# Bias rows loaded on all partitions, and other TensorE work ahead of the first tile

## The chip, the cores and the metric

The kernel runs on one core of a Trainium2 chip. The metric is the device time of one execution in microseconds (us), the median of three runs. The engines are TensorE (PE in the rows; its weight loads are PEld), VectorE (DVE), ScalarE (ACT), GpSimd (POOL) and SyncE (SP, which issues the loads and stores).

## What is computed

One layer over x of 8 sequences, 2048 positions and 512 channels, 16384 rows in all. A gated recurrence with a residual and a layer norm is followed by a linear layer given by its weights in the frequency domain, with a residual and a layer norm again.

```python
xn = (x - mu) / jnp.sqrt(var + LN_EPS) * ln_gamma + ln_beta
delta = jax.nn.sigmoid(jnp.einsum('btd,ds->bts', xn, w_delta) + b_delta)
B_t = jnp.einsum('btd,ds->bts', xn, w_in) + b_in
gate = jax.nn.sigmoid(jnp.einsum('btd,de->bte', xn, w_gate) + b_gate)
# h_t = tanh(h_{t-1} * delta_t @ A + B_t)
y = jnp.swapaxes(jnp.einsum('tbs,se->tbe', hs, C), 0, 1) * gate
return y + x
...
x = _layernorm(x + attn(x))
x = _layernorm(x + real(ifft(fft(x) @ w)) + bias)
```

The layer norm's beta reaches the products as a bias: beta times the gate weights plus `b_gate` is the gate bias, beta times the projection weights plus `b_delta` and `b_in` the bias of the projections.

## The kernel before

The rows are cut into 128 tiles of 128 rows (16 octets of 8). The kernel makes two passes over them with a scan between. In the first pass each tile is normalised (VectorE, with GpSimd for the reciprocal root), transposed by TensorE, split into a high and a low f16 half (ScalarE `hi`, VectorE `low_half`), multiplied by the gate weights and the projection weights (each in f16 halves too), and the gate logits are formed by VectorE (`gate_logits`, L921) and turned into a gate by ScalarE. The scan runs over the recurrence, and the second pass forms the outputs and the linear layer.

Each engine has its own program, written out by hand in slots. In a slot of number n the engines work on neighbouring tiles: VectorE, say, takes the statistics of tile n+3, normalises tile n+2, makes the low half of tile n+1 and the gate logits of tile n-1. Semaphores tie the programs together, every engine works strictly in the order of its program, and the first eight tiles and the last are unrolled, with the preparations between their slots.

The preparations are what the change touches. The gate weights `wg_raw` and the projection weights must be scaled to a power of two before they are split into halves. For this VectorE takes their largest values by partition: `row_max` for the gate weights (two instructions, L760), times gamma (L767), and `amax` (L733) for these and for `wp_fold`, the projection weights times gamma (L763). TensorE then sums these maxima over the partitions with a product with ones (`sum_maxima`, L1117), VectorE makes the scale from the sum (L738 and the rows after it), ScalarE the high halves of the gate weights (`wg_hi`, L469) and VectorE the low ones (`wg_lo`, L781). The products of the first tile wait for these.

The biases are made by f32 products on TensorE. For the gate, `gate_bias_products` multiplies `beta_rep` (beta, spread by ScalarE, L435) with the raw gate weights in four products (L1134), and a fifth (L1135) of a row of ones with the bias row, loaded to one partition, adds `b_gate`. The sum over the maxima stands between the second and the third of the four. `other_bias_products` follows the products of the first tile: a product that spreads the FFN bias over all partitions (L1140), and eight products of one column each (L1143) for the biases of the projections, from `wp_rep`, which VectorE copies out of the small weights (L784) after the split of the gate weights. VectorE reads the three results out of their banks (L792, L796, L798) in the slots of tile 1.

Of the loads, the x tiles, the gate weights and the tables of the Fourier transform go through SP's queue, in the order of the program. The small weights (gamma, beta, projections), the constants, the bias rows and A and C go through ScalarE's.

## Time and profile before

| what | us |
|---|---|
| median of 3 runs | 955.33 (955.02 to 956.43) |
| the profiled execution | 954.58 |
| its span | 952.8 |
| TensorE busy | 919.6 |
| VectorE busy | 755.5 |
| ScalarE busy | 561.2 |
| GpSimd busy | 515.0 |

The profile is of one execution. Its span runs from the first to the last recorded instruction, and 1.8 us lie around it. A busy TensorE isn't TensorE at its peak, as the ends of its matmuls are modelled and overlapped. The timeline gives the start and the duration of each instruction or of a run of like instructions; where one starts before the one ahead of it has ended, the distance of the starts is what it takes of the engine's time. An f32 product shows as two instructions.

### The profile page before, as it was taken

To read this page: it belongs to the slowest core of one execution; us is meant where nothing else is said; L and a number is where in the kernel's file an instruction comes from. 1 tells how busy PE (TensorE), PEld (TensorE's weight loads), DVE (VectorE), ACT (ScalarE), POOL (GpSimd) and SP (SyncE) were. 2 spreads that over 40 slices of the span, in tenths; PEclk is the share of its full clock that TensorE was granted. 3 is DMA by queue.
4 is the path that set the end of the run, shared out by engine and by line. 5 is a ranking of instruction groups with operands and counts; after the bars stand their busy time and mean duration, and the time that the engine had idled before them with its cause. 6 is when DMAs were issued, how large, how long until landed. Compare 5 with 4: busy or idle time off the path is not lost.

```text
span 952.8 us, 19703 instructions
## 1 busy us (share of the span) xinstructions
PE 919.6 (97%) x5748; PEld 513.0 (54%) x5748; DVE 755.5 (79%) x1616; ACT 561.2 (59%) x1047; POOL 515.0 (54%) x1313
## 2 busy tenths in 40 slices
PE   6999999999999999999989999999999999999996
PEld 3555555555555555556775555454545454545453
DVE  6988788887888878888578887878787878787874
ACT  2533333333333333345474788888888888888887
POOL 1422222222222222232217888888888888888884
PEclk9999999999999999999999999999999999999999
DMA  9444455444554445532406576676766666767653
GB/s 328 137 141 146 156 176 176 137 149 155 176 176 137 147 157 176 176 133 93 174 1 174 179 248 233 223 244 223 235 222 240 224 238 221 238 225 239 223 176 133
DMA packets 89483, 175.84 MB, mean 185 GB/s; under 512 B 3057, under 2 KB 5361, under 8 KB 89458
## 3 DMA queue, kind: packets, MB, share of 16 engines
q1 hardware_dynamic: 89024, 175.00, 55.0%
q10 hardware_dynamic: 434, 0.54, 0.2%
q8 instruction: 12, 0.20, 0.1%
q14 instruction: 13, 0.11, 0.0%
HBM read 106.45 MB, written 67.11 MB: 182 GB/s over the span
## 4 chain that ended last, share of the span: by engine, by line
PE 48%; POOL 34%; issue 8%; DVE 5%; ACT 1%; DMA 1%; POOLq 1%; DVEq 0%
POOL x_sb L676 12%; PE bank L1164 12%; PE bank L1167 12%; PE bank L1165 12%; POOL rstd L634 7%; PE bank L1154 6%; POOL rnorm L700 4%; POOL scaled_mean L683 2%; POOL veps L632 2%; PE bank L1209 2%; PE bank L1188 1%; POOL lift_bias L686 1%; POOL rstd L702 1%; POOL nbias L704 1%; PE bank L1191 1%
## 5 line engine op out<-in xcount | busy, mean ns | idle before, releaser
L913 DVE SCALAR_TENSOR_TENSOR lo_sb<-bank,hi_sb 128x512 f16<-128x512 f32 x256 | 176.7, 690 | 84.0 <-ACT hi_sb L443 65.0
L443 ACT ACTIVATE hi_sb<-bank 128x512 f16<-128x512 f32 x128 | 76.4, 597 | 263.8 <-PE bank L1154 263.8
L632 POOL TENSOR_TENSOR veps<-mv,c_eps 128x1 f32<-128x1 f32 x256 | 49.4, 193 | 315.3 <-DVE mv L894 315.3
L1164 PE MATMUL bank<-z_sb,hi_sb 128*128 128x512 f16 x512 | 193.8, 379 | 9.3 <-DVE w_ring L1085 8.2
L1164 PE MATMUL bank<-wg_hi,hi_sb 128*128 128x512 f16 x512 | 194.0, 379 | 1.6 <-ACT hi_sb L443 0.8
L1165 PE MATMUL bank<-wg_lo,hi_sb 128*128 128x512 f16 x512 | 194.0, 379 | 0.0
L1165 PE MATMUL bank<-z_sb,hi_sb 128*128 128x512 f16 x512 | 193.9, 379 | 0.0
L676 POOL TENSOR_TENSOR x_sb<-x_sb,gate_sb 128x512 f32<-128x512 f32 x128 | 163.5, 1277 | 12.1 <-DVE gate_sb L1073 11.3
L1154 PE MATMUL bank<-cst,norm_sb 128*128 128x128 f32 x1024 | 158.7, 278 | 10.0 <-DVE norm_sb L907 8.2
L634 POOL TENSOR_TENSOR rstd<-veps,c_half 128x1 f32<-128x1 f32 x256 | 139.6, 545 | 20.1
L1079 DVE BATCH_NORM_STATS2 bn<-x_sb 128x6 f32<-128x512 f32 x128 | 88.5, 691 | 67.7 <-POOL x_sb L676 67.6
L1154 PEld LDWEIGHTS bank<-cst,norm_sb 128*128 128x128 f32 x1024 | 117.8, 141 | 36.1 <-issue 8.9
L1167 PE MATMUL bank<-z_sb,lo_sb 128*128 128x512 f16 x512 | 131.4, 379 | 0.0
L1167 PE MATMUL bank<-wg_hi,lo_sb 128*128 128x512 f16 x512 | 131.4, 379 | 0.0
L595 ACT ACTIVATE gsum_sb<-w_ring,negmu 128x512 f32<-128x512 f32 x128 | 92.1, 719 | 34.3 <-POOL negmu L691 33.8
L602 ACT ACTIVATE out_sb<-w_ring,nbias,rstd 128x512 f32<-128x512 f32 x127 | 102.5, 807 | 13.7 <-POOL nbias L704 13.2
L587 ACT ACTIVATE norm_sb<-x_sb,lift_bias,rstd 128x512 f32<-128x512 f32 x128 | 102.7, 803 | 0.0
L1085 DVE SCALAR_TENSOR_TENSOR w_ring<-bank,unscale,norm_sb 128x512 f32<-128x512 f32 x128 | 94.9, 742 | 2.4 <-PE bank L1167 2.4
L579 ACT ACTIVATE hi_sb<-bank 128x512 f16<-128x512 f32 x128 | 75.2, 588 | 35.9 <-PE bank L1154 35.6
L921 DVE SCALAR_TENSOR_TENSOR gsum_sb<-bank,unscale,gbias_sb 128x512 f32<-128x512 f32 x128 | 94.9, 742 | 0.1
L1073 DVE SCALAR_TENSOR_TENSOR gate_sb<-bank,unscale,gate_sb 128x512 f32<-128x512 f32 x128 | 92.1, 719 | 0.3 <-PE bank L1308 0.3
L901 DVE BATCH_NORM_STATS2 bn<-x_sb 128x6 f32<-128x512 f32 x128 | 87.5, 683 | 4.8 <-DMA x_sb<-x 4.3
(158 smaller groups left out, 1215.9 us busy)
## 6 DMA issues: line engine op xcount, KB each, us to landing
x_sb<-x SPq DMA_DIRECT2D x63, 1024.0 KB, 6.9
gate_dram<-gate_sb SPq DMA_DIRECT2D x32, 1024.0 KB, 5.4
gate_sb<-gate_dram SPq DMA_DIRECT2D x32, 1024.0 KB, 5.3
out<-out_sb SPq DMA_DIRECT2D x31, 1024.0 KB, 5.3
h_rep<-fourier_constants SPq DMA_DIRECT2D x2, 514.0 KB, 12.8
x_sb<-x SPq DMA_DIRECT2D x2, 512.0 KB, 6.5
w_ring<-w_gate SPq DMA_DIRECT2D x2, 512.0 KB, 6.3
w_re_sb<-w_freq_real SPq DMA_DIRECT2D x1, 1024.0 KB, 12.2
```

The source lines that it names most:

```text
L587: nc.scalar.activation(norm_sb[:, k % 4], x_sb[:, k // 4, k % 4], ACT.Identity, bias=lift_bias[:, k % 4:k % 4 + 1], scale=rstd[:, k % 4:k ...
L595: nc.scalar.activation(gsum_sb[:, k % 2], w_ring[:, k], ACT.Square, bias=negmu[:, k:k + 1], accum_out=vsum[:, k:k + 1]).then_inc(s_sq, 1)
L602: nc.scalar.activation(out_sb[:, k // 4, k % 4], w_ring[:, k], ACT.Identity, bias=nbias2[:, k:k + 1], scale=rstd2[:, k:k + 1]).then_inc(s_ ...
L634: pool.tensor_tensor(rstd[:, c], veps[:, c], c_half[:, 0:1], ALU.pow).then_inc(rstd_ready, 1)
L676: pool.tensor_tensor(x_sb[:, k // 4, k % 4], x_sb[:, k // 4, k % 4], gate_sb[:, k // 4, k % 4], ALU.add).then_inc(s_v, 1)
L913: nc.vector.scalar_tensor_tensor(lo_sb[:, k % 2].rearrange("p t r -> p (t r)"), ps_t[k % 2][:], ROW_SCALE, hi_sb[:, k % 2].rearrange("p t ...
L921: nc.vector.scalar_tensor_tensor(gsum_sb[:, k % 2], ps_g[k % 2][:], unscale[:, 0:1], gbias_sb[:], ALU.mult, ALU.add).then_inc(s_gsum, 1)
L1085: nc.vector.scalar_tensor_tensor(w_ring[:, k], ps_g[k % 2][:], unscale[:, 3:4], norm_sb[:, k % 4], ALU.mult, ALU.add, accum_out=wsum[:, k: ...
L1154: last = nc.tensor.transpose(ps_t[k % 2][:, t * P:(t + 1) * P], norm_sb[:, k % 4, t * P:(t + 1) * P], ident)
L1164: nc.tensor.matmul(dst, hi_sb[:, k % 2, t], w_hi[:, t], start=(t == 0), stop=False)
L1165: nc.tensor.matmul(dst, hi_sb[:, k % 2, t], w_lo[:, t], start=False, stop=False)
L1167: last = nc.tensor.matmul(dst, lo_sb[:, k % 2, t], w_hi[:, t], start=False, stop=(t == KT - 1))
```

## The change

The bias rows come from the host on all 128 partitions, are loaded in two transfers through SP's queue, and VectorE adds the gate's row itself and scales the FFN's row from the loaded tile; the two products that did this (L1135, L1140) are gone. The transfer of A and C moves from ScalarE's queue to SP's. The copies for the projection biases, the fold of the projection weights and their maximum move on VectorE ahead of the first tile's statistics, and the eight products for the projection biases move on TensorE ahead of the first tile's transposes. Ahead of these, TensorE runs ten f32 products of ones with ones (128 columns) into a bank that nobody reads.

```diff
+WARM_PRODUCTS = 10
...
-        bias_row = sb("bias_row", [1, 2, D])
+        bias_rep = sb("bias_rep", [P, 2, D])
...
             sp.dma_start(x_sb[:, 0, 2:4], x_v[0, 0][:, 2:4]).then_inc(s_xl[0], 16)
+            sp.dma_start(bias_rep[:, 0], bias_rows[:, 0]).then_inc(s_brow[0], 16)
             load_x(0, 1, s_xl)
+            sp.dma_start(a_c_sb[:], a_and_c).then_inc(s_a_c, 16)
+            sp.dma_start(bias_rep[:, 1], bias_rows[:, 1]).then_inc(s_brow[1], 16)
...
-            act.dma_start(bias_row[:], bias_rows).then_inc(s_brow, 16)
...
-            act.dma_start(a_c_sb[:], a_and_c).then_inc(s_a_c, 16)
...
+            def prepare_projections():
+
+                dve.wait_ge(s_small, 16)
+                for a in range(2):
+                    last = nc.vector.tensor_copy(
+                        wp_rep[:, a], wp_raw[:, :, a * STATE:(a + 1) * STATE]
+                        .rearrange("p t (o s) -> p t o s", o=1).to_broadcast([P, KT, BATCH, STATE]))
+                last.then_inc(s_wprep, 1)
+                wait_own(nc.vector.tensor_tensor(
+                    wp_fold[:], wp_raw, gamma_sb.rearrange("p (t o) -> p t o", o=1)
+                    .to_broadcast([P, KT, 2 * STATE]), ALU.mult))
+                largest(1, wp_fold[:].rearrange("p t n -> p (t n)"))
...
-                wait_own(nc.vector.tensor_copy(gbias_sb[:], bank[7][:]))
+                dve.wait_ge(s_brow[0], 16)
+                wait_own(nc.vector.tensor_tensor(gbias_sb[:], bank[7][:], bias_rep[:, 0], ALU.add))
...
-                dve.wait_ge(s_bias_mm, 2)
-                wait_own(nc.vector.tensor_scalar(fbias_sb[:], bank[6][:], 1.0 / (LIFT * D),
+                dve.wait_ge(s_brow[1], 16)
+                wait_own(nc.vector.tensor_scalar(fbias_sb[:], bias_rep[:, 1], 1.0 / (LIFT * D),
                                                  None, ALU.mult))
+                dve.wait_ge(s_zbias_mm, 1)
...
+                if isinstance(n, int) and n == -3:
+                    prepare_projections()
...
+            def raise_clock():
+                pe.wait_ge(s_ones, 1)
+                for i in range(WARM_PRODUCTS):
+                    nc.tensor.matmul(bank[6][:, 0:P], ones_sb[:], ones_sb[:], start=True, stop=True)
...
+            raise_clock()
+            projection_bias_products()
             pe.wait_ge(s_cst, 16)
...
-                if isinstance(n, int) and n == 0:
-                    other_bias_products()
```

TensorE's program from its start to the transposes of the second tile, before (L1154 are transposes, L1134 and L1135 the gate bias, L1117 the sum of the maxima):

```order
L1154 MATMUL bank<-cst,norm_sb 128x128 x4
L1134 MATMUL bank<-w_ring,beta_rep 128x512 x2
L1117 MATMUL bank<-amax,ones_sb 128x2
L1134 MATMUL bank<-w_ring,beta_rep 128x512 x2
L1135 MATMUL bank<-bias_row,ones_sb 128x512
L1154 MATMUL bank<-cst,norm_sb 128x128 x4
```

and the same stretch of TensorE's program after the change (L1148 are the products of ones, L1154 those of the projection biases, L1165 the transposes, L1141 the gate bias, L1125 the sum of the maxima):

```order
L1148 MATMUL bank<-ones_sb 128x128 x10
L1154 MATMUL bank<-small_sb,wp_rep 128x1 x8
L1165 MATMUL bank<-cst,norm_sb 128x128 x4
L1141 MATMUL bank<-w_ring,beta_rep 128x512 x2
L1125 MATMUL bank<-amax,ones_sb 128x2
L1141 MATMUL bank<-w_ring,beta_rep 128x512 x2
L1165 MATMUL bank<-cst,norm_sb 128x128 x4
```

Eighteen products stand ahead of the first transposes, and the one from the bias row has gone. On TensorE between the last products of the first tile and the first of the second, before:

```order
L1191 MATMUL bank<-wp_halves,lo_sb 128x32 x4
L1140 MATMUL bank<-bias_row,ones_sb 128x512
L1143 MATMUL bank<-small_sb,wp_rep 128x1 x8
L1154 MATMUL bank<-cst,norm_sb 128x128 x4
L1164 MATMUL bank<-wg_hi,hi_sb 128x512
```

After the change the transposes of the third tile (L1165) follow the first tile's products at once, with nothing between the two. On VectorE from its start to the maxima, before:

```order
L901 BN_STATS bn<-x_sb 128x6
L894 BN_AGGR mv<-bn 128x2
L901 BN_STATS bn<-x_sb 128x6
L907 TENSOR_SCALAR norm_sb<-x_sb,mv,rstd 128x512
L894 BN_AGGR mv<-bn 128x2
L760 TENSOR_REDUCE row_max<-w_ring 128x2
L763 TENSOR_TENSOR wp_fold<-small_sb 128x128
L760 TENSOR_REDUCE row_max<-w_ring 128x2
L767 TENSOR_TENSOR row_max_g<-row_max,small_sb 128x4
L733 TENSOR_REDUCE amax<-wp_fold 128x1
L733 TENSOR_REDUCE amax<-row_max_g 128x1
```

and the same stretch of VectorE's program after it:

```order
L738 COPY wp_rep<-small_sb 128x512 x2
L742 TENSOR_TENSOR wp_fold<-small_sb 128x128
L748 TENSOR_REDUCE amax<-wp_fold 128x1
L907 BN_STATS bn<-x_sb 128x6
L900 BN_AGGR mv<-bn 128x2
L907 BN_STATS bn<-x_sb 128x6
L913 TENSOR_SCALAR norm_sb<-x_sb,mv,rstd 128x512
L900 BN_AGGR mv<-bn 128x2
L774 TENSOR_REDUCE row_max<-w_ring 128x2 x2
L777 TENSOR_TENSOR row_max_g<-row_max,small_sb 128x4
L748 TENSOR_REDUCE amax<-row_max_g 128x1
```

The copies, the fold and its maximum have moved ahead of the first statistics, out of the row between the first norm and the maxima and out of the place behind the split of the gate weights.

## Rows read from the trace of the kernel before

**Rows 1.** TensorE's waits, 0 to 445 us: total, times, longest.

```profile
PE bank L1154 <- DVE norm_sb L907: 8.2, 1, 8.2
...
PE bank L1164 <- DVE gsum_sb L921: 0.6, 1, 0.6
```

**Rows 2.** Busy time by stretch: length, engines (instructions), clock, DMA share, GB/s.

```profile
24.46:55.38 30.92, 29.30 (x216) 16.36 (x214) 29.48 (x70) 16.13 (x31) 13.74 (x24) 1.00 0.37 127
55.38:440.00 384.62, 384.62 (x2819) 218.68 (x2817) 313.45 (x637) 145.96 (x288) 94.54 (x236) 1.00 0.47 155
```

**Rows 3.** Timeline of VectorE: start, duration, instruction, idle before and its releaser.

```profile
0.84 0.17 DVE L729 MEMSET ones_sb<- 128x128 f32 x1 [0.84 <-PEq L1385]
...
5.47 0.70 DVE L901 BATCH_NORM_STATS2 bn<-x_sb 128x6 f32<-128x512 f32 x1 [4.33 <-DMA x_sb<-x]
...
9.12 0.28 DVE L763 TENSOR_TENSOR wp_fold<-small_sb 128x128 f32<-128x128 f32 x1
...
10.76 0.29 DVE L733 TENSOR_REDUCE amax<-wp_fold 128x1 f32<-128x128 f32 x1
10.97 0.14 DVE L733 TENSOR_REDUCE amax<-row_max_g 128x1 f32<-128x4 f32 x1
...
12.91 0.16 DVE L738 TENSOR_SCALAR amax_pos<-bank 128x2 f32<-128x2 f32 x1 [0.75 <-PE bank L1117]
...
17.39 0.76 DVE L784 COPY wp_rep<-small_sb 128x512 f32<-128x512 f32 x2
18.06 0.69 DVE L901 BATCH_NORM_STATS2 bn<-x_sb 128x6 f32<-128x512 f32 x1
...
19.96 0.55 DVE L907 TENSOR_SCALAR norm_sb<-x_sb,mv,rstd 128x512 f32<-128x512 f32 x1 [0.41 <-POOL rstd L634]
...
23.85 0.69 DVE L913 SCALAR_TENSOR_TENSOR lo_sb<-bank,hi_sb 128x512 f16<-128x512 f32 x1 [0.48 <-ACT hi_sb L443]
24.46 0.74 DVE L921 SCALAR_TENSOR_TENSOR gsum_sb<-bank,unscale,gbias_sb 128x512 f32<-128x512 f32 x1
25.12 0.68 DVE L796 TENSOR_SCALAR fbias_sb<-bank 128x512 f32<-128x512 f32 x1
```

**Rows 4.** Timeline of TensorE, same columns.

```profile
8.16 1.08 PE L1154 MATMUL bank<-cst,norm_sb 128*128 128x128 f32 x4 [8.16 <-DVE norm_sb L907]
9.04 3.62 PE L1134 MATMUL bank<-w_ring,beta_rep 128*128 128x512 f32 x4
12.46 0.42 PE L1117 MATMUL bank<-amax,ones_sb 128*128 128x2 f32 x2
12.74 2.59 PE L1134 MATMUL bank<-w_ring,beta_rep 128*128 128x512 f32 x4
...
19.69 1.12 PE L1140 MATMUL bank<-bias_row,ones_sb 1*128 1x512 f32 x2
20.74 1.95 PE L1143 MATMUL bank<-small_sb,wp_rep 128*128 128x1 f32 x16
22.55 0.63 PE L1154 MATMUL bank<-cst,norm_sb 128*128 128x128 f32 x4
23.02 0.38 PE L1164 MATMUL bank<-wg_hi,hi_sb 128*128 128x512 f16 x1
```

**Rows 5.** Timeline of ScalarE, same columns.

```profile
4.39 0.40 ACT L435 ACTIVATE beta_rep<-ones_sb,small_sb 128x128 f32<-128x128 f32 x1 [1.21 <-DMA small_sb<-small_weights]
...
23.22 0.60 ACT L443 ACTIVATE hi_sb<-bank 128x512 f16<-128x512 f32 x1 [5.62 <-PE bank L1154]
...
34.39 1.06 ACT L484 ACTIVATE h_sb<-w_re_sb 128x1024 f32<-128x1024 f32 x1
```

**Rows 6.** Timeline of TensorE, the last gate instruction alone, from a short window.

```profile
14.73 0.59 PE L1134 MATMUL bank<-w_ring,beta_rep 128*128 128x512 f32 x1
```

**Rows 7.** All transfers, 0 to 40 us, one number for each us.

```profile
GB/s 0 20 63 275 390 388 414 397 401 376 396 383 389 389 385 393 385 377 354 351 347 352 348 287 98 205 406 375 10 0 8 0 0 0 0 0 0 0 45 387
```

**Rows 8.** Timeline of TensorE's weight loads, one at the lower clock.

```profile
9.90 0.33 PEld L1134 LDWEIGHTS bank<-w_ring,beta_rep 128*128 128x128 f32 x1 [0.52 <-issue]
```

More of the change, by code:

```diff
@@ L211, in build @@
         s_xfirst = sem("first_tiles_loaded")
-        s_brow = sem("bias_rows_loaded")
+        s_brow = [sem(f"bias_rows_loaded{i}") for i in range(2)]
+        s_zbias_mm = sem("projection_bias_products")
         s_zbias = sem("biases_ready")
@@ L754, in prepare_gate_weights @@
             def prepare_gate_weights():
-                dve.wait_ge(s_small, 16)
                 for i in range(2):
@@ L761, in prepare_gate_weights @@
                                                    apply_absolute_value=True)
-                    if i == 0:
-                        nc.vector.tensor_tensor(
-                            wp_fold[:], wp_raw, gamma_sb.rearrange("p (t o) -> p t o", o=1)
-                            .to_broadcast([P, KT, 2 * STATE]), ALU.mult)
                 wait_own(last)
                 wait_own(nc.vector.tensor_tensor(row_max_g[:], row_max[:], gamma_sb, ALU.mult))
-                largest(1, wp_fold[:].rearrange("p t n -> p (t n)"))
                 largest(0, row_max_g[:]).then_inc(s_amax, 1)
@@ L782, in prepare_gate_weights @@
                                                    wg_hi[:, t], ALU.mult, ALU.subtract).then_inc(s_wready, 1)
-                for a in range(2):
-                    last = nc.vector.tensor_copy(
-                        wp_rep[:, a], wp_raw[:, :, a * STATE:(a + 1) * STATE]
-                        .rearrange("p t (o s) -> p t o s", o=1).to_broadcast([P, KT, BATCH, STATE]))
-                last.then_inc(s_wprep, 1)
             def prepare_gate_bias():
@@ L1127, in gate_bias_products @@
                 pe.wait_ge(s_brep, 1)
-                pe.wait_ge(s_brow, 16)
                 for t in range(KT):
@@ L1133, in gate_bias_products, with projection_bias_products @@
                         sum_maxima(0)
-                    nc.tensor.matmul(bank[7][:], beta_rep[:, t], wg_raw[:, t], start=(t == 0), stop=False)
-                nc.tensor.matmul(bank[7][:], ones_sb[0:1, :], bias_row[0:1, 0, :], start=False,
-                                 stop=True).then_inc(s_bias_mm, 1)
-            def other_bias_products():
+                    last = nc.tensor.matmul(bank[7][:], beta_rep[:, t], wg_raw[:, t], start=(t == 0),
+                                            stop=(t == KT - 1))
+                last.then_inc(s_bias_mm, 1)
+            def raise_clock():
+                pe.wait_ge(s_ones, 1)
+                for i in range(WARM_PRODUCTS):
+                    nc.tensor.matmul(bank[6][:, 0:P], ones_sb[:], ones_sb[:], start=True, stop=True)
+            def projection_bias_products():
                 pe.wait_ge(s_wprep, 1)
-                nc.tensor.matmul(bank[6][:], ones_sb[0:1, :], bias_row[0:1, 1, :], start=True, stop=True)
                 for a in range(2):
@@ L1145, in other_bias_products @@
                                                 beta_sb[:, t:t + 1], start=(t == 0), stop=(t == KT - 1))
-                last.then_inc(s_bias_mm, 1)
+                last.then_inc(s_zbias_mm, 1)
             def transpose(n, k, norm_done, hi_done, lo_done, t_done):
@@ L1393 @@
                                   axis=1),
-        "bias_rows": np.stack([a["attn_b_gate"], a["ffn_bias"]])[None],
+        "bias_rows": np.tile(np.stack([a["attn_b_gate"], a["ffn_bias"]])[None], (P, 1, 1)),
         "w_gate": np.ascontiguousarray(a["attn_w_gate"]),
```

## The prediction

> **What bounds the kernel now.** I read the times of TensorE's waits first, then the sums by stretch, then the timeline of each engine over the first 30 us, because the change touches only the start. In the first pass, up to 445 us, TensorE (PE) waits 8.2 us for the first normalised tile, and after that for VectorE only once, 0.6 us, in the row L1164 at 51.73 [rows 1]. From 55.38 to 440 it is busy for 384.62 of 384.62 us [rows 2]: in that stretch nothing but TensorE sets the pace, so whatever moves its entry into the stretch moves the rest of the run by as much. The scan and the second pass start from semaphores of the first and carry no clock time of their own.
>
> What sets that entry is VectorE (DVE), not TensorE. Between 24.46 and 55.38 VectorE works 29.48 of 30.92 us [rows 2], and the last wait of TensorE there, 0.62 us before the products at 51.73, ends with the gate logits of VectorE, L921 [rows 1]. So the question is how much earlier VectorE gets through the first 25 us. Its rows [rows 3] show where it loses time there: it starts on x at 5.47; 0.75 us before L738, waiting for TensorE's sum of the maxima; 0.67 us on the copies L784 (17.39 to the next start at 18.06); 0.48 us before the third low half at 23.85, waiting for ScalarE's high half, which starts at 23.22 [rows 5].
>
> Why TensorE is late both times stands in its own rows [rows 4]. The gate products L1134 start at 9.04; the four instructions of the first two take until 12.46, 0.855 us each, although the maxima are ready at 11.11 [rows 3]. With starts 0.855 apart the fourth begins at 11.61; it ends at 12.66 (9.04 + 3.62) and so lasts 1.05 us, while the one at 14.73 lasts 0.59 [rows 6]: the first runs at 1.2 GHz, the second at 2.4. The granted clock in the sums by stretch reads 1.00 and does not show this [rows 2]; the durations do. Of the second four, from 12.74, three take 1.99 us, to 14.73; slow they would take 2.57, fast 1.28, so the clock rose some 1.4 us into them, near 14.1, after TensorE had worked without a gap since 8.16, some 6 us. The second lateness is work in the way: the products L1140 and L1143 run from 19.69, and the transposes of the third tile follow only at 22.55, though its norm was ready at 20.51 (19.96 + 0.55) [rows 3, 4].
>
> **The change part by part,** as VectorE sees it.
>
> (a) The projection work moves ahead of the first tile. VectorE is idle for 4.33 us before 5.47 [rows 3]; the small weights are there at 4.39, when ScalarE starts on them [rows 5]. Two copies take 0.67, the fold L763 0.28 and 0.03 for its own semaphore, the maximum L733 0.21 to the next start: 4.39 + 1.19 = 5.58. The first statistics slip by 0.11 us. In return the maximum (0.29, but 0.21 from 10.76 to 10.97) and the fold at 9.12 (0.28, so 0.20 by the same overlap) leave the row between norm and maxima. Net 0.30 us earlier; the low half of the first tile then ends at 11.86 instead of 12.16 (12.91 - 0.75).
>
> (b) The wait of 0.75 us before L738. TensorE starts on the products of ones when the ones are written, about 1.1 (the memset L729 ends at 1.01 [rows 3]). An f32 product is two instructions (L1134 shows eight for four), and at the low clock 128 columns go at 0.22 us per instruction (four transposes in 0.88, 8.16 to 9.04 [rows 4]): 20 x 0.22 = 4.4 us, to 5.5. The 16 instructions of L1143 can start at 5.1, with the copies done, so they follow on. If the clock rises after as long a stretch of work as before, that is near 7.1; by then 7 of the 16 are done at 0.22, the other 9 go at 0.12 (1.95 us for 16 [rows 4]), and TensorE is free at about 8.1, just ahead of the first transposes, 8.16 + 0.11. Then transposes (0.47, as from 22.55 to 23.02, instead of 0.88), four gate instructions at half of 0.855, 1.71, and the sum of the maxima could start at 10.5; it waits for VectorE's maxima at 10.8 and is done by 11.3, while VectorE is busy until 11.86. The wait goes; I leave 0.03 of it. Gain 0.72. What is late next is VectorE itself.
>
> (c) The copies L784 leave the stretch behind the split of the gate weights: 0.67 us earlier for the second pair of statistics (18.06).
>
> (d) The gate bias is now an add of a bank and a tile in place of a copy of a bank. L796, which reads a bank alone, takes 0.68, and L921, which reads a bank and a tile, 0.74 [rows 3]. Loss 0.06; bounds 0 and 0.1.
>
> (e) L1140 and L1143 no longer stand before the third tile's transposes. By the rows above, the first products end near 18.1 (they follow the splits, each 0.67 apart, the last about 16.4), the norm is ready at 18.9, transposes and high half are done at 20.2, and VectorE asks for it at 21.8. The 0.48 us go.
>
> (f) The FFN bias is read from a tile instead of a bank. Before: 0.68 us. The copy L784 of the same size, tile to tile, takes 0.42 (0.76 for two that overlap), the norm L907, the same operation on a tile of the same size, 0.55 [rows 3]. Bounds 0 and 0.26; I take the norm's, because it is the same operation: 0.13. The Trainium skill, "VectorE: DVE Perf Modes", section "Why PSUM operands drop a tier", says that f32 read from a bank goes at the single rate, while its tier table gives a one-source f32 operation on SBUF the double one. The copy L784 agrees (0.42 against the 0.68 of L796), the norm at 0.55 only in part; by the page this term would be 0.26 and the sum 2.37.
>
> The loads cost nothing that I can find. The two bias tiles add 0.52 MB to SP's queue, 1.4 us at its 380 GB/s [rows 7], and the transfer of A and C changes queue. What stands behind them are the second four tiles, wanted by VectorE shortly before the low half at 23.85, and the Fourier tables, wanted by ScalarE at 34.39 [rows 5], about 32 after the change; the queue ran dry at about 24 [rows 7] and would at 25.4. ScalarE loses two issues while it waits anyway. Without that cover it would cost up to 1.4 us.
>
> Sum: 0.30 + 0.72 + 0.67 - 0.06 + 0.48 + 0.13 = 2.24 us. All of it reaches 51.73, since VectorE is busy for nearly all of the time from 24.46 on [rows 2], and TensorE, whose products of the second tile move from 23.02 [rows 4] to about 19.7, by more than the sum, still waits for VectorE at that point. The profiled execution took 954.58 (span 952.8) and would take 952.3; the median of the runs is 0.75 above it, and 955.33 - 2.24 gives **953.1**.
>
> **The rivals.** B, **the clock stays low.** If TensorE is not yet at 2.4 GHz for the gate products, the sum of the maxima comes 0.11 us later than before instead of earlier. Then (a) and (b) together are -0.11, the rest stays: -0.11 + 0.67 - 0.06 + 0.48 + 0.13 = 1.11, that is 954.2. If L1143 also runs at the low clock to its end, 5.5 + 16 x 0.22 = 9.0, the first transposes are 0.7 us later still: 0.4 left, 954.9. For it speaks that the 6 us are one reading of one execution; against it that a rise up to 2 us later than 7.1 would still cost little, since the sum of the maxima has over 1 us to spare, and that L1143 at 20.74 did not slow what came after it (transposes in 0.63 [rows 4]). The Trainium skill, "TensorE: Matmul & The Clock Gate", section "What's actually happening", says that the moment of the rise varies from run to run; no run here shows how far, and it speaks for B in some of the runs.
>
> C, **the gain is eaten on the way.** VectorE leads, but something behind it does not follow: the Fourier tables late for ScalarE, or the loop entered at another phase. TensorE's and VectorE's rows give about 6 us of slack for the tables, so I give it little: 955.3.
>
> D, **slower.** The preparation outlasts the wait that it fills. If each product of ones cannot load its weights beside the product before it, an instruction takes 0.33 (a load at the low clock [rows 8]) + 0.27 = 0.6 us: ten until 7.1, ten more at 0.3, then 1.95 for L1143, and the first transposes start at 12.05. The maxima's sum is then ready for L738 at 12.05 + 0.47 + 1.71 + 0.45 = 14.7, 1.8 us later than before, against 1.22 from (c) to (f): 0.6 us lost, 955.9. It decides from the point where TensorE comes free after 11.5. Against it: the loads of L1134 lie wholly beside its products, and the transposes go at 0.22 each, load included.
>
> **How the numbers follow.** Forecast 0.67, B 0.22, C 0.06, D 0.05. About 0.2% (1.9 us, so 953.4) is what a measurement of this kernel can tell from no change. The forecast's own range, by the bounds of (d) and (f) and the runs' scatter, is 952.2 to 953.9; three quarters and a little more of it lie under 953.4: 0.53. The rest of it, B, C and most of D are within: 0.44. Slower by more than 0.2% would take D at twice its price: 0.03. The range that holds 8 in 10 reaches from 952.0 into B: 954.8.
>
> **What would show it.** In the changed profile: the gate instructions at about 0.43 us pitch and 0.6 each from the first one on (B if 1.06); L738's counterpart at about 11.9 with no idle time for TensorE; the first statistics at 5.6; the second pair of statistics at 16.4; the third tile's low half at 21.8 with no wait for ScalarE; the FFN bias at 0.55; TensorE's last wait, for the gate logits, at 49.5 instead of 51.73. The prediction is wrong if TensorE is still in L1143 at 9, if VectorE waits for the sum of the maxima, or if the products from 49.5 on do not run as tightly as before.

## The result, and the profile after

| kernel | median, us | lowest to highest | runs |
|---|---|---|---|
| before | 954.89 | 954.24 to 956.43 | 22 |
| changed | 953.37 | 951.57 to 954.94 | 22 |

The ratio is 0.9982, with a 95% interval of 0.9975 to 0.9988: 1.7 us faster, 0.18%, just inside the 0.2% that the prediction had called the limit of a measurement. The two medians lie 1.52 us apart. The runs of the changed kernel spread over 3.4 us, those of the kernel before over 2.2. The profiled execution took 952.73 (span 950.9). One run below of the bias rows alone (1357.08 us, granted clock 0.66) and one of the kernel before beside it (1066.92, 0.85) fell into a slow state and are left out of every figure.

TensorE's waits up to 60 us in the changed kernel answer to [rows 1]:

```profile
PE bank L1165 <- DVE norm_sb L913: 1.8, 2, 1.1
...
PE bank L1175 <- DVE gsum_sb L927: 0.6, 1, 0.6
```

The wait of 8.2 us for the first norm is filled, and the last wait, for the gate logits, is still 0.6: VectorE still sets TensorE's entry into the busy stretch. Its timeline, answering to [rows 3] and ending with the logits on which that last wait ends (before: 50.84, with TensorE's wait of [rows 1] behind it):

```profile
4.93 0.76 DVE L738 COPY wp_rep<-small_sb 128x512 f32<-128x512 f32 x2 [3.79 <-DMA small_sb<-small_weights]
...
6.13 0.68 DVE L907 BATCH_NORM_STATS2 bn<-x_sb 128x6 f32<-128x512 f32 x1
...
11.21 0.16 DVE L748 TENSOR_REDUCE amax<-row_max_g 128x1 f32<-128x4 f32 x1
...
12.79 0.16 DVE L753 TENSOR_SCALAR amax_pos<-bank 128x2 f32<-128x2 f32 x1 [0.36 <-PE bank L1125]
...
17.27 0.69 DVE L907 BATCH_NORM_STATS2 bn<-x_sb 128x6 f32<-128x512 f32 x1
...
20.49 0.69 DVE L797 TENSOR_TENSOR gbias_sb<-bank,bias_rep 128x512 f32<-128x512 f32 x1
...
22.50 0.66 DVE L919 SCALAR_TENSOR_TENSOR lo_sb<-bank,hi_sb 128x512 f16<-128x512 f32 x1
...
23.73 0.42 DVE L801 TENSOR_SCALAR fbias_sb<-bias_rep 128x512 f32<-128x512 f32 x1
...
49.18 0.74 DVE L927 SCALAR_TENSOR_TENSOR gsum_sb<-bank,unscale,gbias_sb 128x512 f32<-128x512 f32 x1
```

Set beside before, VectorE is 0.66 us late at the first statistics (6.13 for 5.47), 0.24 late at the maxima (11.21 for 10.97), 0.12 early when it has the sum of the maxima (12.79 for 12.91), 0.79 early at the second statistics (17.27 for 18.06), 1.35 at the third low half (22.50 for 23.85) and 1.66 at the logits. Nearly the whole gain is made between 12.8 and 24.2; what the first 12 us were to bring is missing. TensorE's timeline, answering to [rows 4], tells why:

```profile
1.06 4.37 PE L1148 MATMUL bank<-ones_sb 128*128 128x128 f32 x20 [1.06 <-DVE ones_sb L731]
5.75 1.95 PE L1154 MATMUL bank<-small_sb,wp_rep 128*128 128x1 f32 x16 [0.32 <-DVE wp_rep L738]
8.81 1.09 PE L1165 MATMUL bank<-cst,norm_sb 128*128 128x128 f32 x4 [1.12 <-DVE norm_sb L913]
9.69 2.95 PE L1141 MATMUL bank<-w_ring,beta_rep 128*128 128x512 f32 x4
12.47 0.28 PE L1125 MATMUL bank<-amax,ones_sb 128*128 128x2 f32 x2
```

The ones take 4.37 us; where the clock stays low to their end they take 4.64 (second profile, below). Their starts lie 0.21 us apart and only the last two 0.19 and 0.11, so the clock rose near 5.0, in the last of them. The projection products go at the high clock (1.95 us, as in [rows 4]). But the transposes take 1.09 us, as they did cold, that is at the low clock, in [rows 4] (1.08), and the first gate products start slow. The sums by stretch (length, engines, granted clock, DMA share, GB/s) show the clock falling back in between, from 8.4 to about 11.8 us:

```profile
5.00:8.00 3.00, 2.37 (x20) 2.09 (x18) 2.53 (x7) 1.21 (x4) 0.74 (x2) 1.00 1.05 401
8.00:8.50 0.50, 0.00 (x0) 0.00 (x0) 0.39 (x1) 0.00 (x0) 0.00 (x0) 0.92 1.05 385
8.50:11.50 3.00, 2.69 (x7) 1.69 (x8) 2.93 (x7) 0.60 (x1) 0.75 (x2) 0.50 1.04 388
```

### The profile page after: what moved, and what is told of

Its sections match the earlier page's. It is cut to its first block, busy times and chain, and to the rows that moved or that the text cites. A ratio compares the mean times of both kernels' runs of the same rounds, so it can differ in the third digit from the quotient of the medians.

```text
span 950.9 us, 19736 instructions
## 1 busy us (share of the span) xinstructions
PE 921.6 (97%) x5764; PEld 515.9 (54%) x5764; DVE 755.1 (79%) x1616; ACT 561.0 (59%) x1047; POOL 515.0 (54%) x1313
## 4 chain that ended last, share of the span: by engine, by line
PE 50%; POOL 31%; issue 8%; DVE 5%; ACT 1%; DMA 1%; POOLq 1%; DVEq 0%; ACTq 0%
PE bank L1175 12%; PE bank L1178 12%; PE bank L1176 12%; POOL x_sb L678 11%; PE bank L1165 7%; POOL rstd L636 6%; POOL rnorm L702 4%; POOL scaled_mean L685 2%; PE bank L1222 2%; POOL veps L634 2%; PE bank L1201 1%; POOL lift_bias L688 1%; POOL rstd L704 1%; PE bank L1204 1%; POOL nbias L706 1%
## 5 line engine op out<-in xcount | busy, mean ns | idle before, releaser
L678 POOL TENSOR_TENSOR x_sb<-x_sb,gate_sb 128x512 f32<-128x512 f32 x128 | 163.4, 1277 | 11.6 <-DVE gate_sb L1081 11.4
L1165 PE MATMUL bank<-cst,norm_sb 128*128 128x128 f32 x1024 | 158.7, 278 | 3.7 <-ACT norm_sb L589 1.9
L1087 DVE BATCH_NORM_STATS2 bn<-x_sb 128x6 f32<-128x512 f32 x128 | 88.5, 691 | 66.8 <-POOL x_sb L678 66.8
L1165 PEld LDWEIGHTS bank<-cst,norm_sb 128*128 128x128 f32 x1024 | 117.8, 141 | 29.7 <-ACT norm_sb L589 2.9
L1093 DVE SCALAR_TENSOR_TENSOR w_ring<-bank,unscale,norm_sb 128x512 f32<-128x512 f32 x128 | 95.0, 742 | 2.4 <-PE bank L1178 2.4
L1175 PEld LDWEIGHTS bank<-z_sb,hi_sb 128*128 128x128 f16 x512 | 49.9, 97 | 73.5 <-issue 26.8
## 6 DMA issues: line engine op xcount, KB each, us to landing
h_rep<-fourier_constants SPq DMA_DIRECT2D x2, 514.0 KB, 12.4
x_sb<-x SPq DMA_DIRECT2D x2, 512.0 KB, 6.0
w_ring<-w_gate SPq DMA_DIRECT2D x2, 512.0 KB, 6.2
```

What stands on the lines that cost most here:

```text
L678: pool.tensor_tensor(x_sb[:, k // 4, k % 4], x_sb[:, k // 4, k % 4], gate_sb[:, k // 4, k % 4], ALU.add).then_inc(s_v, 1)
L1093: nc.vector.scalar_tensor_tensor(w_ring[:, k], ps_g[k % 2][:], unscale[:, 3:4], norm_sb[:, k % 4], ALU.mult, ALU.add, accum_out=wsum[:, k: ...
L1165: last = nc.tensor.transpose(ps_t[k % 2][:, t * P:(t + 1) * P], norm_sb[:, k % 4, t * P:(t + 1) * P], ident)
L1175: nc.tensor.matmul(dst, hi_sb[:, k % 2, t], w_hi[:, t], start=(t == 0), stop=False)
```

## The experiments

Two theories were set up (T1 and T2 below). Theory 1: the missing gain is the clock, which rises with the ones and falls again before the gate products. Theory 2: it is the later first statistics, and the clock hardly matters. Kernels of one group shared a chip and the runs of the kernel before there, with medians of 954.85, 955.58 and 954.59 in the three groups; each ratio is to these runs, and each kernel was profiled in one execution. This table gives, from each kernel's profile in us, when VectorE begins on the small weights (in kernels that keep the copies behind the split: when ScalarE does), the first statistics, the length of the first four gate instructions (3.62 cold, 1.88 at the high clock), VectorE's start after the sum of the maxima with its idle time before it, the second statistics, and the start of the last gate logits that TensorE waits for.

| kernel | small | stats | gate | sum read (idle) | 2nd stats | logits |
|---|---|---|---|---|---|---|
| before | 4.39 | 5.47 | 3.62 | 12.91 (0.75) | 18.06 | 50.84 |
| changed | 4.93 | 6.13 | 2.95 | 12.79 (0.36) | 17.27 | 49.18 |
| changed, again | 4.76 | 5.96 | 3.59 | 13.65 (1.38) | 18.13 | 50.04 |
| no ones | 5.10 | 6.30 | 3.62 | 14.09 (1.49) | 18.57 | 50.48 |
| six ones more behind | 5.16 | 6.36 | 2.04 | 13.32 (0.63) | 17.80 | 49.71 |
| 18 ones, projections behind tile | 5.01 | 6.21 | 1.88 | 12.43 (0) | 16.89 | 48.79 |
| fold later | 5.03 | 5.71 | 3.55 | 12.63 (0.58) | 17.11 | 49.02 |
| before + 18 ones | 4.36 | 5.45 | 1.88 | 12.07 (0) | 17.20 | 50.66 |
| before + bias rows | 5.29 | 5.63 | 3.62 | 13.08 (0.75) | 18.23 | 50.13 |
| 18 ones, behind tile, fold later | 4.66 | 5.34 | 1.88 | 11.61 (0) | 16.07 | 47.98 |
| changed, loads back | 4.34 | 5.54 | 3.62 | 13.51 (0.80) | 17.99 | 49.91 |
| 18 ones, projections ahead | 4.96 | 6.16 | 1.88 | 12.37 (0) | 16.85 | 48.78 |
| ten ones, projections behind tile | 5.08 | 6.28 | 3.62 | 13.72 (1.14) | 18.20 | 50.12 |
| 18 ones, behind, fold later, loads back | 4.27 | 5.32 | 1.88 | 12.75 (0) | 17.22 | 49.15 |

### First group: the clock and the statistics

Without the ones:

```diff
-            raise_clock()
             projection_bias_products()
```

> The changed kernel without its ten products of ones. T1 (the clock: it rises with the products of ones and falls again before the gate products, so that only part of the lower-clock time is saved): the transposes and the first gate instructions all run at 1.2 GHz, the sum of the maxima comes at about 13.1 us after 8.81 + 0.88 + 3.42, VectorE waits about 1.1 us for it instead of 0.36, and the kernel takes 0.5 to 0.8 us more than the changed one, about 954.0. T2 (the start: the later first statistics ate the missing gain and the clock hardly matters): within 0.2 us of the changed kernel, 953.4.

Measured: 953.60 (953.07 to 954.54), ratio 0.9988 (0.9979 to 0.9997). TensorE's timeline:

```profile
5.92 3.57 PE L1154 MATMUL bank<-small_sb,wp_rep 128*128 128x1 f32 x16 [5.92 <-DVE wp_rep L738]
9.35 1.09 PE L1165 MATMUL bank<-cst,norm_sb 128*128 128x128 f32 x4
```

Cold, the 16 one-column instructions take 3.57 us instead of 1.95 and push the transposes to 9.35, where the norm was ready near 8.8. VectorE then waits 1.49 us for the sum. The median lies between the two forecasts and does not part the theories.

Six more ones behind the projection products:

```diff
             projection_bias_products()
+            for i in range(6):
+                nc.tensor.matmul(bank[6][:, 0:P], ones_sb[:], ones_sb[:], start=True, stop=True)
```

> The changed kernel with six more products of ones behind the projection products, so that TensorE works up to the first transposes (1.3 us at 2.4 GHz, 2.6 us at 1.2). T1: the clock does not fall before the gate products, the gate instructions go at 0.43 us each, VectorE's wait of 0.36 us for the sum of the maxima goes, 953.0. T2: no change beyond 0.2 us, 953.4.

Measured: 953.38 (951.84 to 955.91), ratio 0.9987 (0.9977 to 0.9997). The granted clock was at 0.50 from about 8.0 to 11.4 in this profile too, and the six fell into it:

```profile
5.97 1.95 PE L1154 MATMUL bank<-small_sb,wp_rep 128*128 128x1 f32 x16 [0.74 <-DVE wp_rep L738]
7.78 2.70 PE L1185 MATMUL bank<-ones_sb 128*128 128x128 f32 x12
10.27 1.06 PE L1165 MATMUL bank<-cst,norm_sb 128*128 128x128 f32 x4
```

At 0.22 us each they held the transposes back until 10.27, 1.5 us longer. Filling the gap behind the one-column products did not keep the clock in this profile. The time is that of theory 2, but the case it was to test, a clock that stays up, did not come about. The profiled execution took 954.88 in a scatter of 4 us, so it need not stand for the others.

Eighteen ones, and the projection products back behind the first tile:

```diff
-WARM_PRODUCTS = 10
+WARM_PRODUCTS = 18
...
             raise_clock()
-            projection_bias_products()
...
+                if isinstance(n, int) and n == 0:
+                    projection_bias_products()
```

> The changed kernel with 18 products of ones in place of ten and the projection products back behind the products of the first tile (where they cost TensorE 1.95 us between 18.9 and 21, 0.7 of it idle in the changed kernel). T1: TensorE is at 2.4 GHz for the gate products, VectorE's wait of 0.36 us goes, and since the third tile's high half is still ready before VectorE asks for it at 22.5, 953.0. If the projection products in their old place cost again what (e) of the prediction gave them, VectorE waits for the high half and it is 953.4 or more. T2: 953.4.

Measured: 952.32 (951.74 to 953.03), ratio 0.9974 (0.9965 to 0.9984). Its slowest run is faster than the fastest without ones (953.07). TensorE's timeline:

```profile
1.06 5.62 PE L1148 MATMUL bank<-ones_sb 128*128 128x128 f32 x36 [1.06 <-DVE ones_sb L731]
8.89 0.63 PE L1165 MATMUL bank<-cst,norm_sb 128*128 128x128 f32 x4 [2.21 <-DVE norm_sb L913]
9.36 1.88 PE L1141 MATMUL bank<-w_ring,beta_rep 128*128 128x512 f32 x4
```

The clock is up at the transposes despite 2.21 us of idle time ahead of them, and VectorE reads the sum at 12.43 without a wait, 1.66 us ahead of the kernel without ones. The medians differ by 1.28 us. The two kernels differ also in the place of the projection products; in the third group eighteen ones with these ahead read the sum at 12.37, so it is the ones that bring the sum forward. Theory 2, in its half that the clock hardly matters, falls.

The fold and its maximum moved into the wait for the first reciprocal root:

```diff
                 last.then_inc(s_wprep, 1)
+
+            def fold_projections():
                 wait_own(nc.vector.tensor_tensor(
...
+                if isinstance(n, int) and n == -2:
+                    fold_projections()
```

> The changed kernel with the fold of the projection weights and its maximum moved on VectorE from ahead of the first statistics into the 0.51 us in which VectorE waits for GpSimd's first reciprocal root. T1 and T2: the first statistics start at about 5.6 instead of 6.13 and everything behind them up to the second pair of statistics is 0.4 to 0.5 us earlier, 952.9. If the start of the statistics is set by x and not by VectorE, nothing moves, 953.4.

Measured: 952.38 (951.75 to 953.51), ratio 0.9976 (0.9966 to 0.9985). The statistics start at 5.71 and the logits gain another 0.16 us over the changed kernel's first profile, although the clock was low from about 9.0 to 12.4. So the late start costs too, by this profile: the maxima come at 10.84, 0.37 us earlier than in the changed kernel, of which the slow gate products leave 0.16 at the sum. The intervals of the two kernels' times overlap and do not show it.

### Second group: single parts, and both mends together

The kernel before with nothing but eighteen ones:

```diff
+            pe.wait_ge(s_ones, 1)
+            for i in range(18):
+                nc.tensor.matmul(bank[6][:, 0:P], ones_sb[:], ones_sb[:], start=True, stop=True)
             pe.wait_ge(s_cst, 16)
```

> The kernel before with 18 products of ones ahead of TensorE's first transposes and nothing else of the change. T1 (the clock, held by products of ones up to the gate products): gate instructions at 0.43 us each, the wait of 0.75 us before the scales goes, and with TensorE earlier most of the 0.48 us before the third low half, too: 1.15 us less than before, about 953.7. T2 (the clock hardly matters): 954.9. Its loads are those of before, so it also tells when the small weights land with them: 4.4 us as in the profile of before, against 4.9 to 5.2 in the profiles of the changed kernel and its variants.

Measured: 955.18 (954.00 to 955.54), ratio 0.9991 (0.9982 to 1.0). Theory 1's 953.7 was missed, though the gate instructions took 1.88. VectorE leads before by 0.84 us at the sum, by 0.86 at the second statistics and by 1.42 at the FFN bias (23.70 for 25.12), yet by only 0.18 at the logits. The cause starts here, on TensorE, with the clock in the sums by stretch:

```profile
19.33 1.95 PE L1143 MATMUL bank<-small_sb,wp_rep 128*128 128x1 f32 x16
21.14 0.63 PE L1154 MATMUL bank<-cst,norm_sb 128*128 128x128 f32 x4
...
22.25 0.63 PE L1164 MATMUL bank<-wg_hi,hi_sb 128*128 128x512 f16 x1
```

```profile
21.00:21.50 0.50, 0.50 (x7) 0.50 (x7) 0.47 (x2) 0.00 (x0) 0.00 (x0) 1.00 1.11 354
21.50:22.00 0.50, 0.50 (x5) 0.34 (x4) 0.46 (x2) 0.19 (x1) 0.00 (x0) 0.81 1.15 360
22.00:22.50 0.50, 0.50 (x3) 0.15 (x1) 0.50 (x3) 0.40 (x1) 0.00 (x0) 0.50 1.02 350
```

The clock fell at about 21.8 and stayed low to 25.2, with TensorE never idle, right behind the product from the bias row and the one-column products. The 0.38 us products of the second tile take 0.63. VectorE loses its lead where it waits for the high halves that come late by it, 1.12 us in all:

```profile
27.40 0.69 DVE L913 SCALAR_TENSOR_TENSOR lo_sb<-bank,hi_sb 128x512 f16<-128x512 f32 x1 [0.46 <-ACT hi_sb L443]
...
30.69 0.69 DVE L913 SCALAR_TENSOR_TENSOR lo_sb<-bank,hi_sb 128x512 f16<-128x512 f32 x1 [0.66 <-ACT hi_sb L443]
```

Seven of the eleven runs, with a mean granted clock of 0.996 or 0.997, took 955.14 to 955.54, and the other four, at 0.998, 954.00 to 954.42, which fits a fall in most runs that costs about 1.2 us; only one was profiled, so this is argued.

The kernel before with the bias rows alone (their loads, the add and the scaling, L1135 and L1140 gone, A and C on SyncE's queue):

```diff
-                nc.tensor.matmul(bank[7][:], ones_sb[0:1, :], bias_row[0:1, 0, :], start=False,
-                                 stop=True).then_inc(s_bias_mm, 1)
...
-                nc.tensor.matmul(bank[6][:], ones_sb[0:1, :], bias_row[0:1, 1, :], start=True, stop=True)
```

> The kernel before with the bias rows loaded on all partitions (through SP's queue, with A and C) and the two products that spread them gone; projection products, copies, fold and clock as before. If (e) and (f) of the prediction hold with the sizes that the changed profile shows: 0.48 to 0.56 for the third tile's high half, 0.26 for the FFN bias, 0.8 us less than before, about 954.1. If the projection products alone still make the high half late, only 0.3, 954.6. And if the small weights land at 4.9 here, the later landing comes with these loads.

Measured: 953.88 (953.24 to 955.35), ratio 0.9982 (0.9973 to 0.9990), as low as that of the whole change. In its profile VectorE gains nothing up to the second statistics (18.23; 0.17 late) and is 0.71 us early at the logits, from the third low half, which no longer waits, and the FFN bias at 0.42. These 0.71 us agree with the 0.8 expected; the 1.70 between the medians does not, and where the other microsecond comes from is open. Its small weights landed at 5.29, and x at 5.63.

Eighteen ones, projection products behind the first tile, fold later (the diffs of both above, together):

> The changed kernel with both edits that brought it down: 18 products of ones with the projection products behind the first tile, and the fold with its maximum in the wait for the first reciprocal root. T1: with the clock held, VectorE no longer waits for the sum of the maxima, so the 0.5 us at the first statistics come through in full on top of the 952.3 of the first edit: 951.8, under both kernels. T2: the two do not add up, 952.3.

Measured: 952.62 (951.99 to 953.79), ratio 0.9970 (0.9960 to 0.9980), the lowest of all, but not the 951.8 of theory 1. VectorE's timeline:

```profile
5.34 0.69 DVE L909 BATCH_NORM_STATS2 bn<-x_sb 128x6 f32<-128x512 f32 x1
...
11.61 0.15 DVE L755 TENSOR_SCALAR amax_pos<-bank 128x2 f32<-128x2 f32 x1
...
47.98 0.74 DVE L929 SCALAR_TENSOR_TENSOR gsum_sb<-bank,unscale,gbias_sb 128x512 f32<-128x512 f32 x1
```

It leads before by 1.30 us at the sum and 2.86 at the logits, with no wait for TensorE on the way. In the profiles the two mends add up: 0.81 us at the logits over eighteen ones without the later fold. In the times they do not show: the ratio lies below those of both single mends and of the changed kernel, but the intervals overlap.

The changed kernel with the three loads back on ScalarE's queue:

```diff
-            sp.dma_start(bias_rep[:, 0], bias_rows[:, 0]).then_inc(s_brow[0], 16)
...
+            act.dma_start(bias_rep[:, 0], bias_rows[:, 0]).then_inc(s_brow[0], 16)
+            act.dma_start(bias_rep[:, 1], bias_rows[:, 1]).then_inc(s_brow[1], 16)
...
+            act.dma_start(a_c_sb[:], a_and_c).then_inc(s_a_c, 16)
```

> The changed kernel with the two bias tiles and A and C loaded through ScalarE's queue, at the places of before. If the later landing of the small weights comes with the loads on SP's queue, they land at 4.4 us, the first statistics start at 5.6 and the kernel takes 0.4 to 0.5 us less than the changed one, about 952.9. If it is not the loads, 4.9 to 5.2 and 953.4.

Measured: 954.07 (953.40 to 955.79), ratio 0.9986 (0.9977 to 0.9995). The small weights land at 4.34 again and the statistics start at 5.54, so the delay belongs to the loads' places. But the clock had not risen when the ones ended: the one-column products took 3.41 us, the gate instructions 3.62. And VectorE waits for the gate weights, which it did not before:

```profile
10.05 1.22 DVE L774 TENSOR_REDUCE row_max<-w_ring 128x2 f32<-128x1024 f32 x1 [0.79 <-DMA w_ring<-w_gate]
```

So the time, above both forecasts (952.9 and 953.4), does not tell what the earlier landing is worth.

### Third group: the one-column products, and the change again

Eighteen ones with the projection products still ahead (only the number is changed):

> The changed kernel with eighteen products of ones in place of ten, the projection products still ahead of the first tile. The ones end at about 6.7 us, the 16 one-column products follow without a gap to about 8.6, the first transposes come at 8.7 to 8.9. Theory 1 (the one-column products let the clock fall, gap or no gap): the granted clock drops to 0.50 between 8.5 and 10, the gate instructions run at 0.85 us pitch for some of the four, the sum of the maxima is late, VectorE's second statistics start at 17.2 and the median is 953.2 to 953.6, no better than the changed kernel. Rival (the gap of about 1 us before the first transposes let it fall): no fall, gate instructions at 0.43, second statistics at 16.9, median 952.3 as with the products behind the first tile.

Measured: 952.63 (951.56 to 953.91), ratio 0.9978 (0.9969 to 0.9987). TensorE's timeline:

```profile
6.54 1.84 PE L1154 MATMUL bank<-small_sb,wp_rep 128*128 128x1 f32 x16
8.84 0.63 PE L1165 MATMUL bank<-cst,norm_sb 128*128 128x128 f32 x4 [0.46 <-DVE norm_sb L913]
```

No fall: one-column products do not always bring one, and the expectation that theory 1 gave here is missed. The logits stand at 48.78, as in the kernel with the products behind the tile.

Ten ones with the projection products behind the first tile:

> The changed kernel with its ten products of ones, the projection products put behind the first tile's products: the other half of the kernel with eighteen ones, which was at 952.3. If the length of the work right up to the first transposes is what counts, TensorE stands idle from 5.4 to 8.9 here and the clock is at 0.50 for the gate products: second statistics at 17.5 or later, median about 953.5 to 953.9, near the kernel without ones (953.6). If the one-column products alone were the fault, ten ones do as well as eighteen: no fall before 9, second statistics at 16.9, median 952.3.

Measured: 953.21 (951.52 to 954.22), ratio 0.9980 (0.9971 to 0.9989). The transposes come at 8.96 after 3.27 us of idle time and take 1.09, the gate instructions 3.62. The profile is the slowest of the eleven runs; three with a mean granted clock of 0.997, against 0.998 in the profile, took 951.52 to 952.09, so it does not stand for all. Taking the one-column products away from the ten ones did not help here. In all five profiles with eighteen ones the first four gate instructions take 1.88 us, wherever the projection products stand; in all five with ten (the kernel with six more left out), 2.95 to 3.62. The times do not part the two as clearly: the intervals of the ratios overlap.

Both mends, with the loads on ScalarE's queue:

> Eighteen ones, projection products behind the first tile, fold and its maximum in the wait for the first reciprocal root, and the loads of the bias tiles and of A and C issued by ScalarE as the A and C load was before. If the later landing of the small weights (4.66 to 5.29 with the loads on SyncE's queue, 4.34 to 4.39 otherwise) comes from the queue that carries the added loads, they land at 4.35, the first statistics start near 5.0, the second near 15.8, and the median is 0.2 to 0.4 us below that of the same kernel with the loads on SyncE's queue (0.9970 of before): about 0.9967. If the landing is scatter, no difference: 0.9970.

Measured: 952.98 (952.47 to 954.13), ratio 0.9983 (0.9974 to 0.9992); no better. The small weights land at 4.27, but VectorE now waits for other loads:

```profile
5.32 0.69 DVE L909 BATCH_NORM_STATS2 bn<-x_sb 128x6 f32<-128x512 f32 x1 [0.29 <-DMA x_sb<-x]
...
10.17 1.22 DVE L776 TENSOR_REDUCE row_max<-w_ring 128x2 f32<-128x1024 f32 x1 [1.07 <-DMA w_ring<-w_gate]
```

The bias tiles are 0.52 MB that have to come at some time, and in these 10 us somebody waits for them on either queue: the small weights on the one, the gate weights on the other. Loads issued only when both of these have landed were not tried.

The changed kernel a second time:

> The changed kernel itself, a second time, beside the kernels above on one chip. If the granted clock falls after the one-column products as a rule, its profile shows 0.50 somewhere between 8 and 12 us again, gate instructions at about 0.85 us pitch in part, second statistics at 17.2 to 17.6, and a median 0.8 to 1.2 us above that of eighteen ones with the products behind the first tile. If its first profile was an exception, gate instructions at 0.43 throughout and second statistics at 16.9. The small weights land at 4.7 to 5.3 if the queue of the added loads delays them, at 4.35 if the first profile was scatter.

Measured: 953.17 (952.00 to 954.06), ratio 0.9983 (0.9974 to 0.9992). This profile is of another kind than the first. TensorE, and VectorE where it reads the sum:

```profile
1.05 4.64 PE L1148 MATMUL bank<-ones_sb 128*128 128x128 f32 x20 [1.05 <-DVE ones_sb L731]
5.58 3.57 PE L1154 MATMUL bank<-small_sb,wp_rep 128*128 128x1 f32 x16
9.01 1.09 PE L1165 MATMUL bank<-cst,norm_sb 128*128 128x128 f32 x4
9.90 3.59 PE L1141 MATMUL bank<-w_ring,beta_rep 128*128 128x512 f32 x4
```

```profile
13.65 0.16 DVE L753 TENSOR_SCALAR amax_pos<-bank 128x2 f32<-128x2 f32 x1 [1.38 <-PE bank L1125]
```

TensorE works without a gap from 1.05 to 13.3 and stays at the low clock nearly all that time: the clock did not rise within the ones, nor within the projection products. VectorE's lead at the logits is 0.80 us, against 1.66 in the first profile. The 22 runs of the comparison hold both kinds, as it seems: of the nine with a mean granted clock of 0.996, as in the first profile, eight took 951.94 to 953.34; of the seven with 0.998 or 0.999, as in the second, six took 953.39 to 953.93. Only the two profiles show the clock itself.

## Why the prediction was right and where it missed

The median of 953.37 lies 0.3 us above the predicted 953.1 and inside the range. The gain was further off than the time: 2.24 us were forecast and 1.52 measured between the medians (1.7 by the ratio), and the time came out nearer because the three runs of the kernel before, from which it was counted, stood 0.44 us above the 954.89 of the comparison. That is luck, and so is a part of the gain: (a) and (b) fell short by 0.90 us in the first profile and by 1.76 in the second, while (c) to (f) gave 0.31 more than forecast. By two of its own signs the prediction was wrong: VectorE waits for the sum of the maxima in both profiles (0.36 and 1.38 us), and in the second TensorE is still in the projection products at 9. The likeliest case, faster by over 0.2%, was missed narrowly: 0.18%, with an interval from 0.12 to 0.25.

- **What bounds:** right. In every profile above TensorE's last wait is for the gate logits, and VectorE's lead there is the gain of the first pass.
- **(a), the first step that failed:** "the small weights are there at 4.39", and so "the loads cost nothing that I can find". They landed at 4.93 and 4.76. The sum of copies, fold and maximum was right to 0.01 us (4.93 + 1.19 = 6.12, start 6.13), but the first statistics slipped by 0.66 and 0.49 instead of 0.11, and at the maxima VectorE was 0.24 and 0.09 late where 0.30 early had been forecast. With the loads on SyncE's queue the small weights landed between 4.66 and 5.29 in ten profiles, with them, or with the loads of the kernel before, on ScalarE's between 4.27 and 4.39 in four. Which of the three loads delays them stays open.
- **(b), the second step that failed:** the clock's rise was taken from one reading (6 us) and taken to last. Term (b) was worth 0.36 us in the first profile and -0.65 in the second (-0.09 at the maxima, -0.74 at the sum), not 0.72. With eighteen ones the moment of the rise can be read: the starts of the ones lie 0.21 us apart up to it and 0.11 behind it, and the spacing changes at 3.9 us in two profiles (5.62 and 5.64 for all the ones, projections behind and ahead), at 4.7 in before with ones (6.03), at 6.4 in both mends with the loads back (6.80) and at 6.9 in both mends (7.06). Ten ones end at about 5.5, in the middle of that. If the clock is up by then, the projection products take 1.95 us; if not, as in three of the profiles with ones or without (3.41 to 3.57), it did not rise while they ran. And where it was up, it fell before or in the gate products in three of the four profiles with the projection products ahead. "TensorE: Matmul & The Clock Gate" of the Trainium skill, section "What's actually happening", says that the moment of the rise varies from run to run; 3.9 to 6.9 is how far it did in these five profiles.
- **(c):** right. From the sum to the second statistics VectorE took 5.15 us before and 4.48 after: 0.67.
- **(d):** 0.06 forecast, 0 measured; add and copy both take 0.69.
- **(e):** 0.48 forecast. From the second statistics to the third low half VectorE took 5.79 and takes 5.23, so 0.56, with the wait gone.
- **(f):** 0.13 forecast, 0.26 measured (0.42 for 0.68). The taken row, the norm, was the wrong neighbour, and the copy the right one. "VectorE: DVE Perf Modes" of the Trainium skill, section "Why PSUM operands drop a tier", has f32 read from a bank at the single rate, from which the prediction had worked out 0.26 beside its sum; the trace agrees.

From (c) to (f) the changed kernel's first profile gains 1.53 us (0.12 at the sum, 1.65 at the projection bias, 24.18 for 25.83) where 1.22 was forecast; from (a) and (b) 0.12 where 1.02 was. In the second profile these two are -0.74, and 0.80 is left.

**Rivals.** B is what happened in the second profile. Its second case, with L1143 slow to its end, put (a) and (b) together at -0.82, and the second profile has -0.74. The first profile is a third case that was not among the rivals, a clock that rises and falls back. C did not come: the tables came in time, and 1.66 at the logits is 1.65 at the end of the first pass. D did not come; the products of ones go at 0.22 with their loads beside them.

**What scatters behind the first pass.** Two profiles with the same first pass, eighteen ones with the projections behind and ahead, end it at the same moment, and this row of VectorE's timeline reads alike in both,

```profile
443.56 0.15 DVE L875 SCALAR_TENSOR_TENSOR m_bound<-bank,bias_max 128x1 f32<-128x1 f32 x1
```

and have spans of 950.5 and 952.1: from there on one takes 506.9 and the other 508.5 us (507.2 before). In the slower one TensorE waits 9.0 us in all for the sums of the second pass (L1093) instead of 7.8. The difference builds up evenly: the rows that these waits are for start within 0.04 us of each other at 518.0 (517.99 and 518.03) and 1.52 apart at 921.46 and 922.98. What sets this is open, and it hides differences of 1 us between single profiled times. In one profile a fall of the clock lies here: both mends with the loads back, where it reads 0.50 from 512.0 to 514.5, and where the stretch from the row above (443.92 there) to the first of the second pass's sums (519.56) takes 1.2 us more than in the kernel with eighteen ones behind.

The leads at the logits and the gains in the runs do not match kernel by kernel: without ones 0.36 against 1.25 us between the medians, the bias rows alone 0.71 against 1.70, both mends 2.86 against 2.96. The leads are counted from the one profile of the kernel before; how its other executions went through the first pass is not shown.

## What to carry to other kernels

Products that only warm TensorE should run on past the latest rise that the profiles show within the ones (6.9 us here); ten ended in the middle of the scatter, and eighteen cost nearly nothing, since TensorE waits there anyway. A load added at the start can hold up a small first load on the other queue, and here half a us of that went into the row that sets the end. Time each part alone too: the bias rows by themselves had as low a ratio as the whole change, though their profile accounts for only 0.71 us of it.

## What the hardware showed

- The granted clock read 1.00 in the sums by stretch where the durations were those of the low clock, in every cold start: before (1.00 from 8 to 14 us, where [rows 4, 8] show the low clock), without ones, and in the second profile of the change. It read 0.50 only where the clock had risen and fallen. The prediction names [rows 2] for this reading, which begin only at 24.46; in the kernel before, while the gate instructions go 0.855 us apart, it is:

```profile
10.00:11.00 1.00, 1.00 (x3) 0.48 (x2) 0.93 (x4) 0.00 (x0) 0.00 (x0) 1.00 1.06 396
```

- At the high clock, one-column f32 products were followed by a fall, 2.0 to 3.1 us after their start, in four of the eleven profiles that ran them so: the changed kernel, six ones more, fold later, and before with ones, the last with TensorE busy throughout. In the other seven nothing fell behind them. Whether they bring the fall is not shown.
- An idle stretch of 2.21 us did not bring the clock down (eighteen ones, projections behind).
